# Output projection wholly behind the experts, with attention's rows and the residual loaded later

### Which function is being tuned?

```python
xn = _layernorm(x, axis=-1)                       # x: 4 x 2048 x 2048
# attention, 16 heads of 128
qkv = jnp.einsum('btc,oc->bto', x, W_qkv)
q, k = rms_norm(rope(q)), rms_norm(rope(k))
attn = softmax(causal(q @ k.T * scale))
out = jnp.einsum('btc,oc->bto', attn @ v, W_o)    # the output projection
# experts
gate_up = jnp.einsum('TD,EDF->TEF', x, gate_up_proj)
g, u = jnp.split(gate_up, 2, axis=-1)
next_states = jnp.einsum('TEF,EFD->TED', u * jax.nn.silu(g), down_proj)
next_states = (next_states * router_weights[..., None]).sum(axis=1)

x = x + attention(xn) + experts(xn)
```

### What does the change do?

SPARE goes from 22 to 8, so attention's steps are spread over 14 more expert steps. All W steps come behind the last expert step. SyncE loads attention's rows, and then the residual, once the second-to-last weight piece of the experts has landed; before, the residual was loaded first, as soon as attention ended. GpSimd loads output weights 4 to 10 behind the last scatter, not ahead of it. VectorE adds one gathered part behind every second W step from the twelfth on, and the rest at the end.

```diff
-SPARE = 22
+SPARE = 8
 def schedule():
...
-    slots, ends = every[:-SPARE], every[-NT:]
+    slots = every[:-SPARE]
...
-        if i in ends:
-            out.append(wo[ends.index(i)])
     assert pos == len(att)
-    return out + wo[NT:]
+    return out + wo
...
                 dve_w(vector, u, v)
-                if u > 0:
-                    upto = (u * NT + v + 1 - NT) * 2 // 3
-                    for s in range(sums, upto):
-                        dve_sum(vector, s)
-                    sums = upto
+
+                if u * NT + v >= 10 and v % 2 == 1:
+                    dve_sum(vector, sums)
+                    sums += 1
...
                 dve_dn(vector, u, v)
+        for s in range(sums, 2 * NT):
+            dve_sum(vector, s)
...
                 scatter_y(gpsimd, late[0], late[1])
+                if late == (NB - 1, 1):
+
+                    for j in range(4, 11):
+                        load_wo(gpsimd, j)
                 late = None
...
-                if (kind, u, v) == ("DN", NB - 1, 0):
-
-                    for j in range(4, 11):
-                        load_wo(gpsimd, j)
-        if late is not None:
-            scatter_y(gpsimd, late[0], late[1])
...
-        sync.dma_start(out=resid[:].rearrange("p (tb d) -> p tb d", d=D),
-                       in_=x_d[:].rearrange("tb p d -> p tb d")[:, 0:NT, :]).then_inc(res_in, 16)
+
+        last = NE * NPC - 2
+        sync.wait_ge(r_in[last % NR], 16 * (last // NR + 1))
         sync.wait_ge(at_st[0], 16 * H)
         sync.wait_ge(at_st[1], 16 * H)
         sync.dma_start(out=attn_out[:].rearrange("p (h t) -> p h t", t=TOWN),
                        in_=ao_d[:].rearrange("h p t -> p h t")).then_inc(ao_in, 16)
+        sync.dma_start(out=resid[:].rearrange("p (tb d) -> p tb d", d=D),
+                       in_=x_d[:].rearrange("tb p d -> p tb d")[:, 0:NT, :]).then_inc(res_in, 16)
```

### What did one profiled run look like?

The page is one execution under the profiler, slowest core; times in us unless marked ns, Lnnn a source line. Parts: engine busy times, 40 slices in busy tenths (PEclk is TensorE's granted clock), DMA queues, the critical chain, the costliest instruction groups (busy, mean ns, idle before and its releaser), DMA issues.

```text
span 2612.3 us, 39860 instructions; the slowest of 8 cores (2558.4 to 2612.3 us)
## 1 busy us (share of the span) xinstructions
PE 2139.3 (82%) x12867; PEld 1204.8 (46%) x12867; DVE 946.0 (36%) x2013; ACT 983.7 (38%) x1942; POOL 576.0 (22%) x677
## 2 busy tenths in 40 slices
PE   2338989988988889888988999889988988855865
PEld 2224446444644455445644564446444644422322
DVE  6603432434243423342334224432443244311167
ACT  5404443444344533443344434443544354411000
POOL 0051222222222222222221222222222222211100
PEclk9669999999999999999998999999999999977987
DMA  9912999999999999999999999999999999997699
GB/s 298 186 28 46 176 180 174 163 177 181 176 174 172 178 179 166 174 183 182 172 171 179 178 182 178 185 179 170 180 178 180 179 177 182 180 240 167 128 308 311
DMA packets 112966, 470.11 MB, mean 180 GB/s; under 512 B 52848, under 2 KB 57200, under 8 KB 83056
## 3 DMA queue, kind: packets, MB, share of 16 engines
q0 software_dynamic: 95248, 386.26, 84.0%
q1 hardware_dynamic: 12752, 67.28, 8.0%
q10 hardware_dynamic: 4768, 14.03, 1.4%
HBM read 1373.41 MB, written 84.08 MB: 558 GB/s over the span
## 4 chain that ended last, share of the span: by engine, by line
PE 55%; DMA 25%; issue 5%; DVE 5%; ACT 5%; DVEq 2%; another core or an unknown queue 1%; ACTq 1%; POOL 0%; SPq 0%; POOLq 0%
DMA ring<-wall 19%; PE PM L521 18%; PE PA L443 11%; PE PM L543 10%; PE PA L411 9%; DMA y4b<-y_scr 4%; DMA xn_scr<-xn_tmp 1%; PE PM L500 1%; DVE resid L993 1%; PE PA L476 1%; PE PA L461 1%; ACT sl L643 1%; PE PA L463 1%; DVE gs L957 1%
## 5 line engine op out<-in xcount | busy, mean ns | idle before, releaser
L521 PE MATMUL PM<-ring,xT 128*128 128x384 bf16 x4096 | 728.4, 333 | 82.6 <-DMA ring<-wall 73.7
L521 PEld LDWEIGHTS PM<-ring,xT 128*128 128x128 bf16 x4096 | 403.2, 100 | 370.9 <-issue 119.3
L543 PE MATMUL PM<-ring,hT 128*128 128x512 bf16 x1536 | 397.7, 413 | 62.0 <-DVE hT L1048 29.2
L1068 POOL DMA_INDIRECT ring<-wall,widx x192 | 196.5, 1024 | 824.7 <-PE PM L521 449.3
L443 PE MATMUL PA<-xnT,wring 128*128 128x512 bf16 x1536 | 347.1, 379 | 0.0
L641 ACT ACTIVATE sl<-gs 128x192 f32<-128x192 f32 x256 | 92.9, 363 | 622.1 <-DVE gs L957 619.4
L543 PEld LDWEIGHTS PM<-ring,hT 128*128 128x128 bf16 x1536 | 156.6, 105 | 269.2 <-issue 134.8
L411 PE MATMUL PA<-wring,xnT 128*128 128x256 bf16 x2048 | 241.9, 276 | 44.8 <-issue 43.1
L957 DVE TENSOR_SCALAR gs<-PM 128x192 f32<-128x192 f32 x256 | 91.4, 357 | 455.8 <-PE PM L521 451.0
L1063 POOL DMA_DIRECT2D ring<-wall x190 | 107.4, 565 | 637.9 <-PE PM L543 292.2
L964 DVE TENSOR_TENSOR gs<-gs,sl 128x192 f32<-128x192 f32 x256 | 91.8, 359 | 417.6 <-ACT sl L645 379.5
(11 more groups left out here) (125 smaller groups left out, 2024.3 us busy)
## 6 DMA issues: line engine op xcount, KB each, us to landing
ring<-wall POOLq DMA_DIRECT2D x190, 1536.0 KB
y4b<-y_scr SPq DMA_DIRECT2D x16, 2048.0 KB, 18.9
wring<-watt POOLq DMA_DIRECT2D x56, 512.0 KB
xstage<-x_tiles SPq DMA_DIRECT2D x16, 1024.0 KB, 23.8
resid<-x_tiles SPq DMA_DIRECT2D x1, 8192.0 KB, 60.5
out<-resid ACTq DMA_DIRECT2D x16, 512.0 KB, 13.4
xn_scr<-xn_tmp ACTq DMA_DIRECT2D x8, 512.0 KB, 18.0
ao_scr<-atst SPq DMA_DIRECT2D x32, 128.0 KB
```

The lines of the kernel that those rows point to most:

```text
L521: mm = tensor.matmul(out=PM[bank][:, 0:384], lhsT=xT[b % 2][:, k * P:(k + 1) * P], rhs=buf[:, k * 384:(k + 1) * 384], start=(k == 0), stop ...
L543: mm = tensor.matmul(out=PM[bank][:], lhsT=hT[:, j * P:(j + 1) * P], rhs=buf[:, j * 1024 + c * 512: j * 1024 + (c + 1) * 512], start=(j == ...
L1068: gpsimd.indirect_dma_start(out=ring[n % NR][:], out_offset=None, in_=wall_d[:], in_offset=bass.IndirectOffsetOnAxis(ap=widx[:, i * 33 + e ...
```

### What were the times without the change?

| | us |
|---|---|
| median of 3 runs (2612.37 to 2835.53) | 2624.08 |
| profiled execution, its own time | 2613.83 |
| profiled execution, span of the slowest core (core 1) | 2612.3 |
| PE busy | 2139.3 (82%) |
| DVE, ACT, POOL busy | 946.0, 983.7, 576.0 |
| chain that ended last: PE, DMA | 55%, 25% |
| of it DMA `ring<-wall`, DMA `y4b<-y_scr` | 19%, 4% |

### Did it help?

New time over old: 0.9847, so faster.

| | before | after |
|---|---|---|
| median of four executions | 2618.36 us | 2577.36 us |
| ratio | | 0.9847, 95% interval 0.9805 to 0.9889 |
| profiled execution, its own time | 2613.83 | 2577.23 |
| span of the slowest core | 2612.3 (core 1) | 2575.7 (core 4) |
| mean of the eight core spans | 2589.2 | 2558.5 |

The kernel is 1.5% faster, some 40 us. The mean of the eight core spans is given too, because which core is the slowest changes from one execution to the next.

A forecast was written before the change was run, and what follows sets the result against it. The prediction took transfers to bound the kernel near its end: experts ending some 68 us sooner, less about 20 us for moved loads, leaves 48; with attention's spread 54 us, so about 2560 us from 2613.83, range 2522 to 2598.

The forecast's parts named there:

- Bound by transfers while attention runs, and in the tail: Near the kernel's end: DMA engines full at 177 GB/s while attention runs, and at 285 GB/s in the tail.
- The experts end some 68 us sooner: Last expert steps: weights end 24 us sooner; the 16 us wait for attention's rows and eight output tiles, 28 us, leave.
- The moved 12.6 MB reach about 20 us past the end of the experts: Behind the experts: moved loads take some 42 us at about 300 GB/s, keeping gathered rows from full rate for about 20 us.
- 32 output tiles of 110 us fit beside the tail: After the experts: the output tiles need 110 us of TensorE, which fit beside a tail of some 150 us.
- The split into 24 us for the loads and 44 us for the wait and the tiles: Experts' path: weights end 24 us sooner; a 16 us wait for attention's rows and 28 us of eight output tiles leave.
- A few us from the attention spread: Slots before attention's end: spreading over 14 more slots takes work off TensorE, worth a few us where it sets the pace.
- The rival: Output starts no sooner than 2402, TensorE at lower clock, 32 tiles end at 2623; 2660 us in all; slower given 0.04.

### Why was the prediction right in direction and range, and where its sum was off?

The main cause: near its end the kernel's time is set by its transfers, and the change filled most of the one stretch there in which the DMA engines had little to do. This idle DMA time between 2200 and 2500 us, the hole, fell from 41.0 to 7.2 us a core in the two profiles, and the mean core span by 30.7 us; the time of the slowest core fell from 2618.36 to 2577.36 us. Moving the output steps alone closed half of the hole and took 18 us off the mean core span, moving the two loads alone closed the other half and took 19 us off, and both together (without the new spread of attention) took 39 us off the mean span of another chip.

The prediction was 2560 us, with a range from 2522 to 2598, and the time is 2577. It held a gain of over 2% the likeliest, at 0.54; the 1.5% measured lies in the band that it gave 0.42. Point by point:

- "Bound by transfers while attention runs, and in the tail" was right for the tail: with half of the output's matmuls left out the ratio to the kernel before was 0.9863, where the whole change has 0.9847. For the stage of attention no run shows it directly; what there is, is that the new spread of attention's steps was worth about 2 us of the time.
- "The experts end some 68 us sooner" was right in size: 64 us in the mean of the cores (2424.0 to 2359.8). There was luck in it. The prediction took 9.5 of the 24 MB moved from 2280 to 2386 us for other than the experts', and got weights that land 24 us sooner; the trace has 10.9 MB on SyncE's queue there, which by the same sum gives 32 us, and 76 us in all.
- "The moved 12.6 MB reach about 20 us past the end of the experts" is the step that failed, the term that was mis-sized. The residual took 59.1 us to land in the slowest core, where the sum had 42 us for both loads, and reached 41.9 us past the start of the last expert matmul in the mean of the cores. I had the two loads alone at about 300 GB/s. But seven output weights, the last scatters and the first gathered parts share the DMA engines with them: from 2360 to 2420 the slowest core moved 17 MB (20 us each at 302, 286 and 263 GB/s), of which the two loads are at most 12.6 MB. The sum had 20 us for the loss behind the experts; the first sum of gathered rows came 40 us later behind them than before (73.9 us, not 33.9), and 6 us came back behind it. Of the 40 us, 17 are a later landing of the first gathered rows (51.1 us, not 33.8), close to the 20 forecast. The other 23 us are the new order of VectorE, which adds twelve output tiles before the first sum; the prediction had no term for that. What these 23 us cost is not shown: the DMA share fell only to 0.88 (2440 to 2460), and with half of the output's matmuls left out the sums began 14 us sooner and the time was the same.
- "32 output tiles of 110 us fit beside the tail" was right in that TensorE doesn't hold the end: with half of the matmuls the sums began 14 us sooner, and the stretch from the first sum to the end grew by 13 us (124.9 to 137.9).
- The split into 24 us for the loads and 44 us for the wait and the tiles was wrong as a split of the time: each part alone was worth 18 to 19 us of the mean core span. By these runs, experts that end sooner pay only as far as the transfers behind them can begin sooner too.
- "A few us from the attention spread" was neither shown nor refuted: with the spread undone the median was 2579.6 us beside 2577.3, and the mean span 6 us longer.
- The rival, an output that starts no sooner and runs at TensorE's lower clock throughout, didn't occur. The first output tile starts at 2363 us in the mean of the cores (2382 before), and in the slowest core the clock is 0.50 while TensorE waits for the residual (2400 to 2420) and 1.00 from 2440 to 2520, where the last tile ends.

What I could have read beforehand: with the DMA share at 1.00 before and behind, the idle time in between is a first measure of what can be gained. The prediction noted that little was loaded there, but had no measure from it. Two windows of the kernel before show it: 38 us from 2402 to 2440 at a share of 0.07, and the 16 us ahead of them at 0.67, which is 35 + 5 = 40 us of idle time. That measure, 2618 - 40, is where the time came out. It is no strict bound: when the same change was measured again beside the kernel before, the mean core span fell by 45.1 us.

The Trainium skill, Perfetto Trace Analysis, section Optimization Strategy, advises to find the gaps on the engine that is contended most and what blocks it there; the trace agrees, with the DMA engines as that engine and 41 us as the gap. The section Identifying the Most-Contended Engine on the same page of the Trainium skill warns that the busy share of the 16 DMA engines misleads. Here the idle time by that share came within 3.1 us of the fall of the mean core span in five comparisons of kernels that move the same bytes, and was 11 us short of it in a sixth. It was of less use where bytes were taken away: with the residual's 8.39 MB left out the mean core span fell by 13 us more than with the whole change (measured on another chip) and by 20 us more than with half of the output's matmuls left out (on the same chip), not by the 28 us that 300 GB/s would give. The loads of output weights then landed 35 us behind their issue in the slowest core and held the first sum, together with the order that puts it behind twelve output tiles.

What stays open: why the spread of attention, which leaves a larger hole, is no slower; why the same change took 30.7 us off the mean span in the first pair of profiles and 45.1 us in a later comparison; and whether a residual loaded in smaller parts or behind the output's weights, or sums placed ahead of the twelfth output tile, would shorten the tail. No run tests any of these.

### What carries over to other kernels?

Where the DMA engines are full on both sides of a gap, add up their idle time core by core: here that was about all that reordering gave, although the experts ended 64 us sooner. A load that is moved out of a crowded stage should land in a gap; what didn't fit into the gap here became the next wait, 41.9 us for the residual. And a wait's length isn't its price: without the residual some 13 to 20 us came back. Look at what else the waiting engine has in front of it, since that takes the wait's place.

### What did the runs show of the hardware?

A full DMA share says little of bytes. At a share of about 1.0 the expert weights, which are converted from 32 to 16 bits on their way, moved 177 to 184 GB/s as written; attention's rows and the residual nearly by themselves 413 GB/s (2400 to 2422 with the two loads alone moved); the same two beside output weights and scatters 263 to 286 GB/s (2380 to 2420 in the kernel after). With the two loads alone moved, the residual landed 39.2 us after its issue in the slowest core (39.2 to 47.1 us over the eight cores); with output weights and scatters beside it, 59.1 us (56.0 to 60.5).
